# Delta rule on one core: the guard of the square root becomes its bias, and the engines get another order without loops

## The diff under test

The floor under the sums of squares, `max(ss, 1e-30)` on VectorE, is dropped; a column of 1e-30 is added as the bias of ScalarE's square root instead. `rms_sum` is split in two, so that its second half can be placed by itself. The step functions of TensorE, ScalarE, GpSimd and VectorE call their parts in another order, and some parts one tile later in the numbering (VectorE's steps now reach t4). On VectorE, ScalarE, GpSimd and SyncE the loops are replaced by code written out for all tiles. Line 455 (`pair_taps`) and the other operations themselves stay as they are. In the diff below the removed order of VectorE and the orders of TensorE and ScalarE are cut; VectorE's new step stands in full.

```diff
@@ -284,6 +284,7 @@
         ident = sb("ident", [P, P])
         masks = sb("masks", [P, 2, DD])
         half, eps, zero = sb("half", [P, B]), sb("eps", [P, B]), sb("zero", [P, B])
+        tiny = sb("tiny", [P, 1])
         two = sb("two", [P, 1])
         xT_sb = sb("xT", [P, 2, KB, B * P])
         x_sb = sb("x", [P, B, D])
@@ -338,7 +339,7 @@
         SUBSTITUTION = 2 * (DD - 2)
         MASK_OPS, SOLVE_OPS, JOIN_OPS = KB, SUBSTITUTION + 2, 2
         TAP_OPS = 3 * KB
-        INVERT_OPS, SS_OPS = 5, 3
+        INVERT_OPS, SS_OPS = 5, 2
         RMS_OPS, R_SUM = 6, 2
         W_LOADS = 4
         LOADS = 3
@@ -425,7 +426,7 @@
                     if t4:
                         store(t4)
 
-                pipelined(sp, STEPS, 4, step, 2)
+                unrolled(sp, STEPS, 4, step)
                 sp.wait_ge(new_stored, 16 * STEPS)
                 sp.wait_ge(newT_stored, 16 * STEPS)
 
@@ -435,6 +436,7 @@
                 pool.memset(beta_w[:], 0.0).then_inc(ready, 1)
                 pool.memset(half[:], -0.5)
                 pool.memset(eps[:], LN_EPS)
+                pool.memset(tiny[:], 1e-30)
                 pool.memset(zero[:], 0.0)
                 pool.memset(two[:], 2.0)
                 pool.memset(states[:, 0], 0.0).then_inc(ready, 1)
@@ -486,29 +488,28 @@
                 def step(n):
                     t1, t2, t3, t4 = n.back(1), n.back(2), n.back(3), n.back(4)
                     if t2:
+                        rate_keys(t2)
                         mask_beta(t2)
+                        pair_taps(t2, 2)
+                    if t1:
+                        pair_taps(t1, 0)
+                        copy_history(t1, 2)
+                    if n:
+                        copy_history(n, 0)
                     if t4:
                         scale_outputs(t4)
-                        add_bias(t4)
-                    if t1:
-                        pair_taps(t1, 0)
-                    if n:
-                        copy_history(n, 0)
                     if t1:
                         pair_taps(t1, 1)
-                    if t2:
-                        scale_t(t2)
                     if t4:
                         norm.root(pool, t4, eps, half, zero)
+                    if t2:
+                        scale_t(t2)
+                    if t3:
+                        add_bias(t3)
                     if n:
                         copy_history(n, 1)
-                    if t1:
-                        pair_taps(t1, 2)
-                        rate_keys(t1)
-                    if n:
-                        copy_history(n, 2)
-
-                pipelined(pool, STEPS, 4, step, 2)
+
+                unrolled(pool, STEPS, 4, step)
 
             @block.tensor
             def _(pe):
@@ -607,77 +608,80 @@
 
                 def step(n):
                     t1, t2, t3, t4 = n.back(1), n.back(2), n.back(3), n.back(4)
+                    if t1:
+                        project(t1, 7)
+                    if t3:
+                        predict(t3, 2)
+                    if t1:
+                        project(t1, 8)
                     if t3:
                         update(t3, 2)
                     if t1:
-                        project(t1, 11)
...
@@ -749,7 +753,7 @@
                 def take_root(n):
                     wait(act, ss_made, n, SS_OPS, SS_OPS)
                     wait(act, inverted, n, INVERT_OPS, 0)
-                    act.activation(root[:], ss[:], ACT.Sqrt).then_inc(rooted, 1)
+                    act.activation(root[:], ss[:], ACT.Sqrt, bias=tiny[:]).then_inc(rooted, 1)
 
                 def square_outputs(n):
                     wait(act, read, n, CHUNKS, CHUNKS)
@@ -773,87 +777,91 @@
                 def step(n):
                     t1, t2, t3, t4 = n.back(1), n.back(2), n.back(3), n.back(4)
                     if t1:
-                        taps(t1, 9)
-                        taps(t1, 10)
-                        keep_kq(t1, 0)
-                    if t3:
-                        keep_u(t3, 3)
-                    if t1:
-                        keep(t1, 12)
-                        first_tap(t1, 11)
...
-                pipelined(act, STEPS, 4, step, 2)
+                unrolled(act, STEPS, 4, step)
@@ -899,9 +907,6 @@
                     c = Chain(dve, ss_made, n, SS_OPS)
                     c.count = i
                     c.did(dve.tensor_reduce(ss[:, i], squares[:, i], AX, ALU.add))
-                    if i == 1:
-                        c.settle()
-                        c.did(dve.tensor_scalar(ss[:], ss[:], 1e-30, None, ALU.max))
 
                 def invert_norms(n):
                     c = Chain(dve, inverted, n, INVERT_OPS)
@@ -975,7 +980,12 @@
                 def rms_sum(n):
                     c = Chain(dve, rms, n, RMS_OPS)
                     wait(dve, o_squared, n, 1, 1)
-                    c.link(dve.tensor_reduce(o_ss[:], o_squares[:], AX, ALU.add))
+                    c.did(dve.tensor_reduce(o_ss[:], o_squares[:], AX, ALU.add))
+
+                def rms_add(n):
+                    c = Chain(dve, rms, n, RMS_OPS)
+                    c.count = 1
+                    c.settle()
                     c.link(dve.scalar_tensor_tensor(o_ss[:], q_norm[:, n.parity], DD * RMS_EPS / 4, o_ss[:], ALU.mult, ALU.add))
 
                 def rms_invert(n):
@@ -1006,93 +1016,95 @@
...
                     norm.take_moments(dve, c, n)
 
                 def step(n):
+                    t1, t2, t3, t4 = n.back(1), n.back(2), n.back(3), n.back(4)
+                    if t2:
+                        mask(t2, 0)
+                        mask(t2, 1)
+                    if t1:
+                        turn_beta(t1)
+                    if t2:
+                        join(t2, 2, 1)
+                    if t4:
+                        rms_invert(t4)
+                    if t2:
+                        mask(t2, 2)
+                        mask(t2, 3)
+                    if t3:
+                        carry(t3, 1)
+                    if t2:
+                        to_systems(t2)
+                    if t3:
+                        miss(t3, 2)
+                    if t2:
+                        solve(t2, 0)
+                    if t4:
+                        turn_outputs(t4)
+                    if t1:
+                        join(t1, 0, 0)
+                    if t2:
+                        solve(t2, 1)
+                    if t1:
+                        join(t1, 0, 1)
+                    if t2:
+                        solve(t2, 2)
+                        solve(t2, 3)
+                        turn(t2, 2)
+                    if t4:
+                        add(t4, 0)
+                    if t2:
+                        solve(t2, 4)
+                        solve(t2, 5)
+                        solve(t2, 6)
+                    if t4:
+                        add(t4, 1)
+                        moments(t4)
+                    if t2:
+                        solve(t2, 7)
+                    if t3:
+                        carry(t3, 2)
+                    if t1:
+                        join(t1, 1, 0)
+                    if t2:
+                        solve(t2, 8)
+                    if t3:
+                        miss(t3, 3)
+                    if t2:
+                        solve(t2, 9)
+                        solve(t2, 10)
+                    if t1:
+                        join(t1, 1, 1)
+                    if t2:
+                        solve(t2, 11)
+                        solve(t2, 12)
+                        solve(t2, 13)
+                        solve(t2, 14)
+                    if t1:
+                        turn(t1, 0)
+                    if t2:
+                        from_systems(t2)
+                    if t3:
+                        carry(t3, 3)
+                    if t1:
+                        turn(t1, 1)
+                    if t2:
+                        miss(t2, 0)
+                    if t1:
+                        sum_squares(t1, 0)
+                        sum_squares(t1, 1)
                     if t3:
                         rms_sum(t3)
+                        rms_add(t3)
+                    if t2:
+                        carry(t2, 0)
                     if t1:
                         invert_norms(t1)
                         join(t1, 2, 0)
                     if t2:
                         miss(t2, 1)
                     if isinstance(n.index, int) and n.index == 0:
                         scale_weights()
 
+                unrolled(dve, STEPS, 4, step)
 
 CH = 16
 CD = 64
```

More of the change, by code:

```diff
@@ L488, in step @@
                     if t2:
+                        rate_keys(t2)
                         mask_beta(t2)
+                        pair_taps(t2, 2)
[4 more added lines that the diff above has]
+                        copy_history(n, 0)
                     if t4:
                         scale_outputs(t4)
[L492 to L496 removed]
                     if t1:
                         pair_taps(t1, 1)
```

(156 more changed lines are left out.)

## What the kernel has to compute

```python
k = _short_conv(x @ Wk.T + bk, wk_conv, bk_conv)
q = _short_conv(x @ Wq.T + bq, wq_conv, bq_conv)
v = _short_conv(x @ Wv.T + bv, wv_conv, bv_conv)
beta = jax.nn.sigmoid(x @ Wbeta.T + bbeta)
...
v = jax.nn.silu(v)
knorm = jnp.linalg.norm(k, axis=-1, keepdims=True)
qnorm = jnp.linalg.norm(q, axis=-1, keepdims=True)
k = k / (knorm + EPS)
v = v / (knorm + EPS)
q = q / (qnorm + EPS)
...
def step(S, inp):
    q_t, k_t, v_t, b_t = inp
    pred = jnp.einsum('bhk,bhkv->bhv', k_t, S)
    S = S + b_t[..., None, None] * (k_t[..., None] * (v_t - pred)[..., None, :])
    o_t = jnp.einsum('bhk,bhkv->bhv', q_t, S)
    return (S, o_t)
...
o = _rmsnorm(o, norm_w)
return o.reshape(Bx, Lx, Dx) @ Wo.T + bo
```

## Where the time went without the edit

| | us |
|---|---|
| three timed executions | 2942.61, 2945.44, 2945.38 |
| the profiled execution: its time | 2942.35 |
| the profiled execution: its span on the core | 2940.3 |
| 250 to 900 us: `delta_ss<-delta_ss` (the guard, line 904), 11 instructions | 19.8 busy, 1799 ns each |
| 700 to 750 us: busy time of VectorE / TensorE / ScalarE / GpSimd | 47.78 / 43.50 / 31.89 / 15.16 |
| 930 to 990 us: busy time of VectorE / TensorE / ScalarE / GpSimd | 44.96 / 37.61 / 12.77 / 14.64 |

### Profiler output for the unedited kernel

One profiled execution on the slowest core, in us unless ns is written; L12 is line 12 of the kernel. 1 busy time (PEld: TensorE's weight loads), 2 busy tenths in 40 slices (PEclk: granted clock), 3 DMA queues, 4 the chain that ended last, 5 costly groups with the idle time before them and its releaser, 6 DMA issues. The chain is left out here.

```text
span 2940.3 us, 85155 instructions
## 1 busy us (share of the span) xinstructions
PE 2571.4 (87%) x35310; PEld 1821.1 (62%) x35332; DVE 2263.1 (77%) x4052; ACT 1418.3 (48%) x2549; POOL 475.2 (16%) x662
## 2 busy tenths in 40 slices
PE   7788888898887679999999986987599998988998
PEld 6666666676665446777676753443376776665665
DVE  3899998999999417888888774978678777871787
ACT  6667666766774102333232223544365565551454
POOL 2233223322332100000000000005400000000122
PEclk9899999999997689999999998999899999998999
DMA  2001101111101140121221024519931211112342
GB/s 85 25 11 33 54 32 40 32 48 38 40 32 40 37 182 29 51 69 54 72 65 58 30 68 154 181 67 351 295 120 58 86 58 58 61 54 93 117 128 79
DMA packets 172715, 234.23 MB, mean 80 GB/s; under 512 B 17858, under 2 KB 94018, under 8 KB 171332
## 3 DMA queue, kind: packets, MB, share of 16 engines
q1 hardware_dynamic: 172356, 229.01, 23.6%
HBM read 136.18 MB, written 92.80 MB: 78 GB/s over the span
## 5 line engine op out<-in xcount | busy, mean ns | idle before, releaser
L718 ACT ACTIVATE delta_product<-delta_line,delta_conv_w 128x256 f32<-128x256 f32 x576 | 247.3, 498 | 0.2
L1273 PE MATMUL ctxatt_banks<-ctxatt_xT,ctxatt_wq 128*128 128x256 f32 x1024 | 233.0, 381 | 2.9 <-ACT ctxatt_qT L1349 2.1
L1312 PE MATMUL ctxatt_banks<-ctxatt_wo,ctxatt_oT 128*128 128x512 f32 x512 | 228.1, 598 | 4.9 <-DVE ctxatt_norm_y L1424 4.9
L1273 PEld LDWEIGHTS ctxatt_banks<-ctxatt_xT,ctxatt_wq 128*128 128x128 f32 x1024 | 190.1, 191 | 28.6 <-ACT ctxatt_qT L1349 3.3
L944 DVE TENSOR_TENSOR delta_squares<-delta_t_sys 128x30 f32<-128x30 f32 (+14 forms) x480 | 187.5, 391 | 12.9
L947 DVE TENSOR_TENSOR delta_t_sys<-delta_t_sys,delta_squares 128x30 f32<-128x30 f32 (+14 forms) x480 | 159.3, 332 | 16.6
L1312 PEld LDWEIGHTS ctxatt_banks<-ctxatt_wo,ctxatt_oT 128*128 128x128 f32 x512 | 95.3, 191 | 115.2 <-issue 108.7
L455 POOL TENSOR_TENSOR delta_product<-delta_product 128x1024 f32<-128x1024 f32 x48 | 126.6, 2638 | 238.3 <-ACT delta_product L718 238.3
L2226 PE MATMUL wkv_banks<-decay_woT,wkv_oT 128*128 128x512 f32 x256 | 132.8, 679 | 35.4 <-DVE wkv_oT L2426 35.4
L1359 ACT ACTIVATE ctxatt_probsT<-ctxatt_banks 128x512 f32<-128x512 f32 x128 | 69.5, 594 | 188.8 <-PE ctxatt_banks L1294 188.7
L1349 ACT ACTIVATE ctxatt_qT<-ctxatt_banks 128x512 f32<-128x512 f32 x64 | 38.2, 597 | 226.8 <-PE ctxatt_banks L1273 226.8
(11 more groups left out here) (346 smaller groups left out, 6261.4 us busy)
## 6 DMA issues: line engine op xcount, KB each, us to landing
h<-ffn_hid SPq DMA_DIRECT2D x66, 256.0 KB, 2.1
ffn_hid<-h SPq DMA_DIRECT2D x6, 1536.0 KB
delta_xT<-xT SPq DMA_DIRECT2D x16, 512.0 KB, 5.2
delta_x<-x SPq DMA_DIRECT2D x16, 512.0 KB, 3.7
xT<-delta_newT SPq DMA_DIRECT2D x16, 512.0 KB, 2.9
x<-delta_new SPq DMA_DIRECT2D x16, 512.0 KB, 4.0
ctxatt_xT<-xT SPq DMA_DIRECT2D x16, 512.0 KB, 4.7
ctxatt_x<-x SPq DMA_DIRECT2D x16, 512.0 KB, 4.8
```

The source lines that it names most:

```text
L718: made = act.activation(slot(n, i)[:, j - 1, g].rearrange("p (b t) -> p b t", b=B), line[:, i, g, :, j:j + P], ACT.Copy, scale=conv_w[:, i ...
L1273: mm = pe.matmul(b_q[:, i * B * P:(i + 1) * B * P], wq[:, k, pair * P:(pair + 1) * P], xT_sb[:, n.parity, k], start=k == 0, stop=k == KB - 1)
L1312: mm = pe.matmul(b_o[:], oT[:, b, k, :], wo[:, k, :], start=k == 0, stop=k == PAIRS - 1)
```

## Timing with the edit

New time over old: 0.9976, so close to no change.

The changed kernel takes 2936.75 us (median of 20 executions) against 2945.41 us of the kernel before (20 executions beside them): a ratio of 0.9976, with a 95% interval of 0.9967 to 0.9984. By the ratio that is 0.24% less (some 7 us), by the two medians 8.7 us, where 33 us less were forecast. The profiled execution took 2935.06 us, its span 2933.3 us. The delta-rule stage holds the whole difference between the two profiled executions: its last copy (`delta_newT`) starts at 1038.3 us instead of 1046.3 us.

What follows compares the result with a forecast made beforehand. VectorE was taken to bound the delta-rule stage; 30 us for the guard plus 6 us for the loops, less some 3 us given back, made 2945 - 33 = 2912 us, range 2880 to 2942 us.

Steps and rivals of the forecast that it cites:

- 30 us for the guard: VectorE, 64-column guard: median 1896 ns behind GpSimd's pairing of taps; without it VectorE starts a reduction, 16 x 1.9 = 30 us gained.
- 6 us for the loops: VectorE, head of the loop's turn: 5.1 us in 4 issue gaps, so about 6 us gained for five turns.
- 3 us that would be given back: VectorE under GpSimd's pairing, moved to the head of its next step, mostly over masks reading PSUM: some 3 us lost.
- What bounds the stage: Delta-rule stage, 700 to 750 us: VectorE bounds it, busy 47.78 us of 50; TensorE 43.50, ScalarE 31.89.
- The prediction's case against itself: VectorE's substitution or inversion: two more GpSimd instructions over it per tile, 64 us less 36 gained, 2973 us; slower 0.1.
- The end of the stage: End of the delta-rule stage: a chain of dependent work that stays about as it is.

## Afterwards

### Why the prediction was too high

The prediction was a time of 2912 us, 33 us less. It added 30 us for the guard (the floor `max(ss, 1e-30)` on VectorE, which the change drops) and 6 us for the loops, and took off 3 us that would be given back. The kernel gained 8.7 us by the medians (ratio 0.9976, 0.9967 to 0.9984). The direction and the range of 2880 to 2942 us held; the size did not.

**Main cause.** The guard's 1.9 us on VectorE were almost all a wait for a GpSimd instruction, and taking the waiter away moves the wait. In the changed order the guard no longer stood under that GpSimd instruction: with the guard put back alone, it took a median of 354 ns instead of 1896, and the kernel 2940.05 us (ratio 0.9972, 0.9959 to 0.9985), the same time within the intervals. So its removal was worth nothing there that can be measured. Another GpSimd instruction like it, the pairing of the first taps, now stood over VectorE's inversion of the output norms, whose second operation rose from 191 to 2096 ns in the median. With that one pairing moved later, the kernel took 2927.35 us (ratio 0.9939, 0.9926 to 0.9952). So in the middle of the stage a tile took 59.0 us, after 59.2 us before. Of the 8.0 us by which the stage ended sooner in the profiled executions, 6.9 us lie behind the last of the sixteen solves, where the prediction had expected no change; that the direction held is to that extent luck.

- **What bounds the stage.** It was said that VectorE bounds it, being busy for 47.78 us of 50. It is the busiest engine, but a record counts standing still as busy. By the waits of the program and the trace, the time of a tile follows a loop over the engines: solve on VectorE, scaling on GpSimd, update on TensorE, copy and root on ScalarE, inversion on VectorE, masks' weights on GpSimd, masks on VectorE. That is a reading; not each link was tried by itself. Between the end of one solve and the first mask of the next tile (14.2 us before, 11.6 us after) VectorE fills in other work and waits.
- **The step that failed: 16 x 1.9 = 30 us.** It took the duration of the guard in each of 16 tiles for its price, and held that without the guard VectorE "goes straight into a reduction". It did, and then waited. With the guard alone dropped, in the old order, the kernel took 2937.69 us (ratio 0.9962, 0.9948 to 0.9977), so the term measured 9 to 11 us. VectorE next needed a square root from ScalarE, which was still at other work in its queue: it waited for it 15.0 us in eleven tiles instead of 3.4 us, and a small addition stood 631 instead of 192 ns behind the same pairing. With the root moved ahead in ScalarE's queue as well, that wait fell to 0.5 us and the kernel took 2931.48 us, 6 us less by the medians, but the intervals overlap. The trace of the kernel before had a row that fits the 9 to 11 us: ScalarE waited for the guard's result for 6.2 us in eleven tiles, or 9.0 us in sixteen. In the changed order the term measured nothing clear of noise, as said above.
- **The loops, 6 us.** With the guard dropped and the loops written out too, in the old order, the kernel took 2938.01 us (ratio 0.9957), no different from the guard alone (0.9962). The gaps at the head of the loop went, but the waits for TensorE's products into `missing` rose from 5.2 to 14.1 us in eleven tiles, and one multiplication rose from 193 to 1949 ns behind another GpSimd instruction.
- **The order, some 3 us given back.** The prediction let the pairing that had stood over the guard, moved to the head of GpSimd's step, fall under the masks, and it did (580.26 us, masks from 580.44 us). The next pairing, at 583.95 us, hit the inversion. The prediction's case against itself had named such hits on the substitution or the inversion, with two a tile; one came. The stretch of a tile ahead of the first mask became 2.6 us shorter, and the one from there to the transposition into systems 2.4 us longer. In the first, VectorE waits 1.9 us a tile for GpSimd's masks' weights. The inversion of the output norms and a transposition, which had stood there, went behind the first masks, and a carry went ahead of the inversion of the key norms.
- **The end of the stage, held to stay about as it is.** In the profiled executions it took 65.2 us from the end of the last solve to the last copy, after 72.0 us before. With the guard put back or another part of the new order moved, it took 65.7 to 69.1 us; with the old order it never took less than 72.0 us. The new order did this; which of its moves was not tried.
- **What does not add up.** The guard alone (0.9962) and the new order with written-out loops and the guard (0.9972) each gain about what both gain together (0.9976). Their profiled executions gain in different places. The guard alone dropped ended the last solve 13.0 us sooner and made the stretch behind it 3.4 us longer; the new order with the guard ended the last solve 4.6 us later and made that stretch 6.4 us shorter. With both, the last solve ended 1.1 us sooner: what the guard alone had won in the tiles was gone, in part by the stall of the inversion. How much each other wait costs was not separated: the new waits for the output projection (11.3 us in eleven tiles) were not tried.

### What to carry to other kernels

Here a small operation that took ten times what its size asks for was waiting, and its price was not its duration but, as far as one case shows, what its consumer waited for it. Look up that consumer's row among the waits, and the next thing that the freed engine needs, before multiplying. Where GpSimd and VectorE shut each other out as here, place GpSimd's long instructions under VectorE's transpositions, reductions or reads of PSUM, which kept their usual times, and look after every change of order which small operation now ends together with a GpSimd instruction. An order is not improved one engine at a time: moving the inversion of the output norms ahead by some 7 us on VectorE, with its root on ScalarE, cost some 50 us in all through TensorE's queue. And read the end of a stage by itself: here it gained most of what the stage gained.

### What was not expected of the hardware

The same operation on 64 columns took 1896 ns in one place and 354 ns in another, and one of 32 columns 191 or 2096 ns. It also works the other way: GpSimd's product of 32 columns (line 464) took 1.12 us, 577.19 to 578.31 us, while VectorE's join ran from 577.03 to 578.19 us, and 0.27 us where no join ran beside it. VectorE's reduction of 1024 columns took its usual 1.22 us under a pairing, and so did a transposition with 2.18 us.
